# Second attention's scores as 32-row matmuls on two PSUM banks in turn

## The chip, the cores and the metric

One Trainium2 chip, all 8 cores, one launch of one program. The metric is the device time of the slowest core in microseconds. The cores don't talk to each other: cores 0 to 3 work on the first sequence of the batch and cores 4 to 7 on the second, and each core finishes a quarter (256 tokens) of its sequence's output. Everything up to the last stage is computed by each core for all 1024 tokens of its sequence.

## The reference, cut to what matters

```python
x = x + xattn0(layernorm(x), ctx)      # 8 heads of 64, keys in 4 windows of 16, softmax, bias
x = x + ffn0(layernorm(x))             # one linear pair (no activation between) per 256-token group
x = x + xattn1(layernorm(x), ctx, ctx) # 16 heads of 16, 64 keys, sigmoid
x = x + soft_moe(layernorm(x))         # logits of 1024 slots, softmax over tokens and over slots, gelu

def xattn1(query, key, value):         # the part that the change touches
    q = (query @ Wq.T).reshape(B, L, 16, 16) * 0.25
    k = (key @ Wk.T).reshape(B, 64, 16, 16)
    v = (value @ Wv.T).reshape(B, 64, 16, 16)
    scores = sigmoid(einsum('blhd,bshd->bhls', q, k))
    o = einsum('bhls,bshd->blhd', scores, v).reshape(B, L, E)
    return o @ Wo.T
```

## The kernel before, in words

The 1024 tokens of a sequence are four groups of 256 (`g` 0 to 3), held in `xs`. For each group the kernel goes through four chains, named by letters: A (first attention), B (first feed-forward), C (second attention), D (the soft mixture). Each begins with a layer norm: `stats` and `aggr` on VectorE (L672, L682), `rstd` on GpSimd (L439, the reciprocal root is one slow `pow`, L445), `normed` on VectorE (L699), then `xT`: four transposes on TensorE (L916), a copy out by ScalarE as the high part (L511) and a subtraction by VectorE as the low part (L708).

Precise products are made of three matmuls in a reduced format: `split3` (L289 to L293) multiplies high by low, low by high and high by high into the same accumulator. Each operand therefore has a `_hi` tile (a rounded copy, ScalarE, L509) and a `_lo` tile (the rest, VectorE, L670).

The second attention, for a group: `query` (L1071) makes the 256x256 query projection in bank 2, and `query_out` splits it into `q_hi`, `q_lo`. Heads go in pairs: a pair has 32 rows (two heads of 16), so that 256 rows are 8 pairs, four in each 128-row half (`ct` 0 and 1). The keys of a pair, `kc`, are 32 rows by 128 columns (64 keys for each of its two heads, the other head's rows masked to zero). `sig.g.j` (L1084, j 0 to 3) makes the scores of pairs 2j and 2j+1 into bank 6 (j even) or 7 (j odd), each pair a 128x256 half of the bank; `sig_out.g.j` on ScalarE (L587) applies the sigmoid to the whole bank into `sig[j]`. So the banks are double buffered: `sig.g.j` waits for the sigmoid two steps back (`s_sig` of n - 1, L1098). `val.g.ct` (L1109) multiplies with the values, four pairs side by side as 32-column tiles, into bank 3, and waits for two sigmoids for each `ct` (L1111). `val_out` splits the result (`o_hi`, `o_lo`), `proj` (L1124) projects, and `proj_out` adds to `xs`.

The three products of `split3` are had in two ways. For groups 0 and 1 (`STACKED` is 2) SyncE copies the key tiles and the query tiles by DMA into `kw` and `q_stack`, where the three parts of a pair lie one under the other on 96 rows (L364 to L383: 12 transfers for the keys and 12 for each group), and one 96-row matmul gives a pair's scores (L1105). For groups 2 and 3 the keys are padded: `spread_keys` (GpSimd two memsets L485, ScalarE four copies L576, VectorE four casts L822) writes each pair's 32 rows into 128 rows that are otherwise zero (`kz_hi`, `kz_lo`), and `split3` runs on all 128 rows (L1102).

Other lines that the text names: `heads_k` (L958 to L968) computes with 64 rows, two heads in turn on rows 0 to 63 and 64 to 127 and on two banks; `project_ctx` (L935 to L941) has 128 rows and the same moving width; `fuse` (L1042 to L1053) multiplies the two weights of the feed-forward; `ffn` (L1055) applies them; `se` transposes the slot embeddings through bank 7, and `se_out` (L814 to L817) leaves `se_hi`, `se_lo`; `bias`, `bias_sum` (L414 to L437) are GpSimd's sums for the feed-forward's bias; `L_part` (L1139) are the first logits of the last stage.

The order of the work is written out by hand: `ORDER` (L50 to L83) is one list of steps, and each engine runs, of this list, the steps that it has a part in, in that order. An instruction that waits holds up everything behind it on its engine. Around the change TensorE's order is: `sig.0.0`, `fuse.3.0`, `ffn.2`, `sig.0.1`, `fuse.3.1`, `sig.0.2`, `fuse.3.2`, `sig.0.3`, `val.0.0`, `xT.C.2`, `sig.1.0`, `val.0.1`, `fuse.3.3`, `xT.B.3`, `proj.0`, `sig.1.1`, `query.2`, `sig.1.2`, `ffn.3`, `sig.1.3`, `val.1.0`, `sig.2.0`, `sig.2.1`, `val.1.1`, `sig.2.2`, `sig.2.3`, `xT.C.3`, `xT.D.0`, `proj.1`, `query.3`, `val.2.0`, `val.2.1`, `sig.3.0`, `sig.3.1`, `proj.2`, `sig.3.2`, `sig.3.3`, `val.3.0`, `val.3.1`, `xT.D.1`, `proj.3`. ScalarE's for group 3: `sig_out.3.0`, `normed_out.D.1` (`xn_hi`), `sig_out.3.1`, `sig_out.3.2`, `sig_out.3.3`.

Of the kernel before, what the change touches and what calls it, by code (L numbers as in the profile page):

```python
# [50 lines left out]
warm keys keys_out stats.A.0 aggr.A.0 rstd.A.0 values normed.A.0 fuse.0.0 heads_k values_out stats.A.1 aggr.A.1 heads_k_out bias.0.0  # L51
fuse.0.1 xT.A.0 xT_out.A.0 rstd.A.1 heads_v normed.A.1 scores.0 heads_v_out scores_max.0 bias.0.1 fuse.0.2 bias.0.2 scores_out.0
bias.0.3 bias_sum.0.0 bias_sum.0.1 stats.A.2 xT.A.1 fuse.0.3 aggr.A.2 stats.A.3 softmax.0 softmax_sum.0 xT_out.A.1 softmax_rec.0
heads_v_lo rstd.A.2 zsplit.0 l1_keys softmax_out.0 probsT.0 csplit.0 scores.1 probsT_out.0 wqo attend.0 fuse.1.0 normed.A.2
scores_max.1 scores_out.1 fuse.1.1 attend_out.0 softmax.1 xT.A.2 aggr.A.3 bias.1.0 bias.1.1 bias.1.2 bias.1.3 stats.B.0 aggr.B.0
squares.0 softmax_sum.1 l1_keys_out softmax_rec.1 softmax_out.1 xT_out.A.2 fuse.1.2 squares.1 probsT.1 scores.2 rstd.A.3 rstd.B.0
normed.B.0 probsT_out.1 xT.B.0 scores_max.2 scores_out.2 softmax.2 normed.A.3 softmax_sum.2 attend.1 fuse.1.3 xT_out.B.0
attend_out.1 stats.B.1 wqo_lo se_scale xT.A.3 softmax_rec.2 xT_out.A.3 ffn.0 aggr.B.1 bias_sum.1.0 rstd.B.1 l1_values ffn_out.0
scores.3 csplit.1 softmax_out.2 stats.C.0 probsT.2 l1_values_out probsT_out.2 fuse.2.0 scores_max.3 se.0 aggr.C.0 scores_out.3
softmax.3 normed.B.1 attend.2 rstd.C.0 normed.C.0 softmax_sum.3 xT.C.0 softmax_rec.3 attend_out.2 xT_out.C.0 softmax_out.3 se_out.0  # L60
bias_sum.1.1 bias.2.0 xT.B.1 query.0 probsT.3 zsplit.1 xT_out.B.1 se.1 bias.2.1 se_out.1 stats.B.2 bias.2.2 ffn.1 ffn_out.1 se.2
query_out.0 bias.2.3 bias_sum.2.0 stats.C.1 probsT_out.3 fuse.2.1 fuse.2.2 aggr.C.1 rstd.C.1 aggr.B.2 rstd.B.2 fuse.2.3 se_out.2
normed.C.1 xT.C.1 normed.B.2 bias_sum.2.1 attend.3 xT_out.C.1 se.3 attend_out.3 xT.B.2 query.1 csplit.2 se_out.3 bias.3.0 xT_out.B.2
sig.0.0 fuse.3.0 stats.B.3 zsplit.2 ffn.2 sig_out.0.0 query_out.1 ffn_out.2 aggr.B.3 stats.C.2 aggr.C.2 spread_keys bias.3.1 sig.0.1
bias.3.2 bias.3.3 fuse.3.1 sig_out.0.1 sig.0.2 sig_out.0.2 fuse.3.2 sig.0.3 sig_out.0.3 val.0.0 rstd.C.2 normed.C.2 rstd.B.3 xT.C.2
sig.1.0 normed.B.3 xT_out.C.2 val.0.1 bias_sum.3.0 fuse.3.3 xT.B.3 sig_out.1.0 val_out.0.1 xT_out.B.3 proj.0 proj_out.0 sig.1.1
csplit.3 bias_sum.3.1 query.2 stats.D.0 zsplit.3 sig_out.1.1 sig.1.2 ffn.3 sig_out.1.2 sig.1.3 aggr.D.0 query_out.2 val.1.0
sig_out.1.3 sig.2.0 rstd.D.0 ffn_out.3 sig_out.2.0 sig.2.1 stats.C.3 aggr.C.3 rstd.C.3 normed.D.0 val.1.1 normed.C.3 sig_out.2.1
normed_out.D.0 val_out.1.1 sig.2.2 sig_out.2.2 sig.2.3 sig_out.2.3 xT.C.3 xT.D.0 xT_out.C.3 proj.1 query.3 proj_out.1 val.2.0 w2.0
xT_out.D.0 stats.D.1 w2.1 query_out.3 aggr.D.1 val.2.1 val_out.2.1 rstd.D.1 w2.2 normed.D.1 sig.3.0 sig_out.3.0 sig.3.1  # L70
normed_out.D.1 sig_out.3.1 proj.2 sig.3.2 sig_out.3.2 sig.3.3 proj_out.2 sig_out.3.3 stats.D.2 aggr.D.2 rstd.D.2 val.3.0 val.3.1
xT.D.1 val_out.3.1 xT_out.D.1 normed.D.2 normed_out.D.2 proj.3 xT.D.2 L_part.0.0 proj_out.3 stats.D.3 L_part.1.0 aggr.D.3 L_part.0.1
rstd.D.3 xT_out.D.2 L_part.2.0 normed.D.3 normed_out.D.3 xT.D.3 L_part.1.1 xT_out.D.3 L_part.0.2 L_part.0.3 L_part.1.2 L_part.2.1
L_part.2.2 L_part.1.3 L_out.0 L_part.2.3 T.0 L_out.1 L_out.2 L.3 T_out.0 T.1 T_out.1 L_out.3 L.4 L_out.4 L.5 T.2 L_out.5 S.0 T_out.2
# [4 lines left out]
expert.1.2 expert.1.3 hidden.2.0 expert_out.1.3 S_out.3 hidden_out.2.0 hidden.2.1 hidden_out.2.1 hidden.2.2 hidden_out.2.2
hidden.2.3 own_split.0 hidden_out.2.3 expert.2.0 expert.2.1 hidden.3.0 hidden_out.3.0 expert.2.2 expert.2.3 own_split.1 hidden.3.1  # L80
hidden_out.3.1 own_sumT expert_out.2.3 hidden.3.2 hidden_out.3.2 hidden.3.3 expert.3.0 own_sumT_out expert.3.1 expert.3.2
hidden_out.3.3 expert.3.3 combine.0 expert_out.3.3 combine.1 combine.2 combine.3 finish
# [18 lines left out]
def build(nc, x, packed, wq0T, wk0, wv0, wo0, bo, fw, fb2, wkv1T, wqo1T, slot, w1, w2, out):  # L101
    es = ExitStack()
    with es:
# [227 lines left out]
        def _(sp):  # L331
# [23 lines left out]
            for k in range(WPARTS):
                load_w(1, k)
            sp.dma_start(wqo_f[:, :], wqo1T).then_inc(in_qo, 16)
            sp.dma_start(slot_s[:, :], slot).then_inc(in_slot, 16)

            def fuse(g, k):  # L360
                if g + 2 < GROUPS:
                    load_w(g + 2, k)

            def l1_keys():  # L364

                sp.wait_ge(kc_hid, 1)
                sp.wait_ge(kc_lod, 1)
                for i in range(4):
                    for s, src in enumerate((kc_hi, kc_hi, kc_lo)):
                        sp.dma_start(f(kw[PC * s:PC * (s + 1), :]).rearrange("p (c i n) -> p c i n", c=KT, i=4)[:, :, i, :],  # L370
                                     f(src[PC * i:PC * (i + 1), :]).rearrange("p (c n) -> p c n", c=KT)).then_inc(kw_in, 16)
# [946 lines left out]
```

## Time and profile before

| | |
|---|---|
| runs | 232.75 us median of 3 (231.03 to 233.32) |
| the profiled execution's own time | 231.73 us |
| its span on the slowest core (core 4) | 229.9 us |
| spans of the cores | 227.3 to 229.9 us |
| TensorE busy | 210.4 us, 91% |
| VectorE, ScalarE, GpSimd busy | 140.4, 101.2, 83.6 us |
| the last chain, shares | TensorE 55%, VectorE 22%, ScalarE 9%, DMA 7% |

The profile is of one execution. Its times start at the first instruction of a core. Matmuls overlap: a single one is shown with its whole latency (0.28 us), and what one costs in a stream is the distance between two starts. An fp32 matmul stands as two records (a step of `fuse` has 4 matmuls and 8 records, `heads_k` 16 and 32). "Idle before" in a row says how long the engine had nothing and what ended that.

### The profile page before, as it was taken

The page shows a single profiled execution, that of the slowest core. Times are in us where ns is not written, and L with a number is a line of the kernel's source. Part 1 is how long each engine was busy: PE and PEld are TensorE (multiplying, and loading weights), DVE is VectorE, ACT ScalarE, POOL GpSimd, SP SyncE. Part 2 cuts the span into 40 slices and gives each one's busy share as a digit, 9 for nine tenths or more (in the row PEclk, how much of TensorE's full clock was granted, in tenths as well). Part 3 has the DMA queues.
Part 4 walks back from the last instruction along what each step waited for, and adds up shares of the span by engine and source line. Part 5 has one row for each costly group of instructions (what it writes and reads, how often), then busy time and mean ns, then how long its engine had stood idle before and what let it go on. Part 6 is the DMA issues. An engine that isn't in the chain of part 4 may idle for free.

```text
span 229.9 us, 3927 instructions; the slowest of 8 cores (227.3 to 229.9 us)
## 1 busy us (share of the span) xinstructions
PE 210.4 (91%) x1536; PEld 192.0 (83%) x1536; DVE 140.4 (61%) x269; ACT 101.2 (44%) x177; POOL 83.6 (36%) x92
## 2 busy tenths in 40 slices
PE   8559999967959999999889999999999999999995
PEld 8457879855859997887778878999999999999994
DVE  0041368889887969777765545467779456473711
ACT  2000225532343454467544877957746352343310
POOL 3016839898488989445623000000002080000000
PEclk9855589999999999999999999999999999999999
DMA  5999999735000424050013000000000000000001
GB/s 154 283 192 315 350 334 329 259 111 188 18 1 20 102 57 102 0 184 3 0 46 141 0 3 0 0 3 0 0 3 1 0 3 0 3 0 0 4 0 46
DMA packets 7653, 18.71 MB, mean 81 GB/s; under 512 B 1105, under 2 KB 3793, under 8 KB 7250
## 3 DMA queue, kind: packets, MB, share of 16 engines
q1 hardware_dynamic: 7058, 16.75, 23.1%
q10 hardware_dynamic: 576, 1.70, 3.2%
q8 instruction: 12, 0.20, 0.3%
q14 instruction: 7, 0.06, 0.1%
HBM read 16.23 MB, written 0.26 MB: 72 GB/s over the span
## 4 chain that ended last, share of the span: by engine, by line
PE 55%; DVE 22%; ACT 9%; DMA 7%; issue 4%; POOL 2%; SPq 1%; DVEq 0%; ACTq 0%
PE psum L291 13%; PE psum L293 12%; PE psum L292 12%; PE psum L1050 8%; DMA w12r<-in_fw 7%; ACT ef L606 4%; DVE e_lo L670 4%; DVE small L838 3%; DVE lnA L704 2%; PE psum L927 2%; DVE top L873 2%; POOL small L445 2%; DVE lnB L704 2%; PE psum L966 2%; ACT e_hi L509 1%
## 5 line engine op out<-in xcount | busy, mean ns | idle before, releaser
L1050 PE MATMUL psum<-w12r 128*128 128x256 f32 x128 | 33.7, 415 | 3.0 <-DMA w12r<-in_fw 3.0
L1050 PEld LDWEIGHTS psum<-w12r 128*128 128x128 f32 x128 | 25.5, 208 | 7.1 <-DMA w12r<-in_fw 3.1
L479 POOL TENSOR_TENSOR w_lo<-w_f,w_hi 128x512 fp32r<-128x512 f32 x4 | 5.1, 1290 | 51.9 <-ACT w_hi L509 51.9
L291 PE MATMUL psum<-e_lo,xn_hi 128*128 128x256 f32 x64 | 18.4, 287 | 0.0
L291 PE MATMUL psum<-w_lo,h_hi 128*128 128x256 f32 x64 | 18.3, 286 | 0.0
L291 PE MATMUL psum<-slT_lo,w_hi 128*128 128x256 f32 x64 | 18.3, 286 | 0.0
L292 PE MATMUL psum<-slT_hi,w_lo 128*128 128x256 f32 x64 | 18.1, 283 | 0.0
L292 PE MATMUL psum<-e_hi,xn_lo 128*128 128x256 f32 x64 | 18.1, 283 | 0.0
L293 PE MATMUL psum<-slT_hi,w_hi 128*128 128x256 f32 x64 | 18.1, 283 | 0.0
L293 PE MATMUL psum<-w_hi,h_hi 128*128 128x256 f32 x64 | 18.1, 283 | 0.0
L293 PE MATMUL psum<-e_hi,xn_hi 128*128 128x256 f32 x64 | 18.1, 283 | 0.0
L292 PE MATMUL psum<-w_hi,h_lo 128*128 128x256 f32 x64 | 18.1, 283 | 0.0
L422 POOL TENSOR_TENSOR prod<-w12r,pack 128x512 f32<-128x512 f32 x16 | 16.4, 1044 | 3.7 <-DMA w12r<-in_fw 2.9
L680 DVE BATCH_NORM_STATS2 small<-xs 128x6 f32<-128x256 f32 x32 | 11.9, 414 | 7.4 <-DMA xs<-in_x 7.2
L636 ACT ACTIVATE hf<-psum 128x512 f32<-128x512 f32 x16 | 9.6, 598 | 15.2 <-PE psum L293 15.2
L291 PE MATMUL psum<-xTD_lo,se_hi 128*128 128x256 f32 (+1 forms) x44 | 15.3, 349 | 0.1
L293 PE MATMUL psum<-xTD_hi,se_hi 128*128 128x256 f32 (+1 forms) x44 | 14.6, 332 | 0.0
L292 PE MATMUL psum<-xTD_hi,se_lo 128*128 128x256 f32 (+1 forms) x44 | 14.6, 332 | 0.0
L445 POOL TENSOR_TENSOR small<-small 128x2 f32<-128x2 f32 x16 | 11.7, 728 | 6.3 <-DVE small L697 5.3
L861 DVE CAST h_hi<-hf 128x512 fp32r<-128x512 f32 x16 | 7.7, 483 | 10.2 <-ACT hf L636 10.1
L670 DVE TENSOR_TENSOR e_lo<-psum,e_hi 128x1024 fp32r<-128x1024 f32 x8 | 9.6, 1221 | 7.1 <-ACT e_hi L509 7.1
L606 ACT ACTIVATE ef<-psum,small 128x1024 f32<-128x1024 f32 x8 | 8.9, 1116 | 10.3 <-DVE small L838 10.3
(206 smaller groups left out, 645.3 us busy)
## 6 DMA issues: line engine op xcount, KB each, us to landing
w12r<-in_fw SPq DMA_DIRECT2D x16, 512.0 KB, 16.3
w_f<-in_w SPq DMA_DIRECT2D x2, 1024.0 KB, 4.9
xs<-in_x SPq DMA_DIRECT2D x4, 256.0 KB, 17.2
slot_s<-in_slot SPq DMA_DIRECT2D x1, 1024.0 KB, 19.0
q_stack<-q_hi SPq DMA_DIRECT2D x16, 64.0 KB, 2.0
wk0s<-in_wk ACTq DMA_DIRECT2D x1, 512.0 KB, 7.1
wv0s<-in_wv ACTq DMA_DIRECT2D x1, 512.0 KB, 9.9
wq0s<-in_wq0T SPq DMA_DIRECT2D x1, 512.0 KB, 9.5
```

Of the source, the lines that this page charges most:

```text
L291: nc.tensor.matmul(outp, lhs[0], rhs[1], start=start, stop=False, skip_group_check=True)
L292: nc.tensor.matmul(outp, lhs[1], rhs[0], start=False, stop=False, skip_group_check=True)
L293: return nc.tensor.matmul(outp, lhs[0], rhs[0], start=False, stop=stop, skip_group_check=True)
L422: g_.tensor_tensor(pair_of(prod[:, 2 * k * D:2 * (k + 1) * D]), pair_of(w2k), packs["b1"][:, g * OC + 2 * k:g * OC + 2 * k + 2].unsqueeze( ...
L445: g_.tensor_tensor(sc["rs" + ch], sc["ve" + ch], sc["mhalf"][:, 0:2], ALU.pow).then_inc(rs_ready[ch], 1)
L606: a_.activation(ef[m % 3][:, :], pair(("L", m)), ACT.Exp, bias=sc["ncol"][:, m:m + 1], accum_out=sc["zcol"][:, m:m + 1]).then_inc(l_exp, 1)
L636: a_.activation(hf[j % 2][:, :], bank[4 + j % 2], ACT.Gelu).then_inc(g_act, 1)
L670: v_.tensor_tensor(dst, src, f(hi), ALU.subtract).then_inc(done, 1)
L680: v_.bn_stats(sc["bn" + ch][:, 6 * u:6 * u + 6], xs[:, (2 * g + u) * D:(2 * g + u + 1) * D]).then_inc(bn_done[ch], 1)
L704: v_.tensor_scalar(lnx[ch][:, u * D:(u + 1) * D], xs[:, (2 * g + u) * D:(2 * g + u + 1) * D], sc["mv" + ch][:, 2 * u:2 * u + 1], sc["rs" + ...
L861: v_.tensor_copy(h_hi[j][:, :], hf[j % 2][:, :]).then_inc(g_hi, 1)
L1050: last = mm(bank[5][:, m * D:(m + 1) * D], w12r[g % 2][:, w1c + m * P:w1c + (m + 1) * P], w12r[g % 2][:, w2c:w2c + D], start=c == 0 and m ...
```

## The change

Scores of all four groups are made in one way, with the keys and the queries where they are. `sig` has two steps for a group instead of four. A step (`half`) takes the pairs of two 32-row strips, both `ct` halves, in 12 matmuls of 32 rows, 128 columns and 256 moving columns; strips and banks 6 and 7 alternate from one matmul to the next. `kw`, `q_stack`, `kz`, their transfers, memsets, copies and casts are gone. A sigmoid now holds strip i's pairs of both `ct`, so `val` waits for all four sigmoids of a group, and a sigmoid of group g waits for both `val` steps of group g - 1.

```diff
-            def sig_(g, j):
-
-                n = 4 * g + j
-                if g >= STACKED:
-                    pe_.wait_ge(q_lod, g + 1)
-                    pe_.wait_ge(kz_done, 8)
-                elif j < 2:
-                    pe_.wait_ge(q_in[g % 2][j], 6 * 16 * (g // 2 + 1))
-                if n == 0:
-                    pe_.wait_ge(kw_in, 12 * 16)
+            def sig_(g, half):
+
+                pe_.wait_ge(q_lod, g + 1)
+                if g == 0 and half == 0:
+                    pe_.wait_ge(kc_lod, 1)
                     pe_.wait_ge(x_ready["B"], GROUPS)
-                elif n == 1:
                     pe_.wait_ge(se_lod, 4)
                 else:
-                    pe_.wait_ge(s_sig, n - 1)
-                for i in range(2):
-                    m = 2 * j + i
-                    if g >= STACKED:
-                        last = split3(bank[6 + j % 2][:, i * GT:(i + 1) * GT], both(kz_hi, kz_lo, m * P, P),
-                                      both(q_hi[g % 2], q_lo[g % 2], m // 4 * GT, GT), True, True)
-                        continue
-                    last = mm(bank[6 + j % 2][:, i * GT:(i + 1) * GT], kw[0:3 * PC, m * P:(m + 1) * P],
-                              q_stack[g % 2][0:3 * PC, m * GT:(m + 1) * GT], start=True, stop=True, skip_group_check=True)
-                last.then_inc(s_psum, 1)
+                    pe_.wait_ge(s_sig, 4 * g + 2 * half)
+                for ct in range(KT):
+                    for n, (keys, q) in enumerate(((kc_hi, q_lo), (kc_lo, q_hi), (kc_hi, q_hi))):
+                        for i in range(2):
+                            rows = slice(PC * (2 * half + i), PC * (2 * half + i + 1))
+                            last = mm(bank[6 + i][:, ct * GT:(ct + 1) * GT], keys[rows, ct * P:(ct + 1) * P],
+                                      q[g % 2][rows, ct * GT:(ct + 1) * GT], start=n == 0, stop=n == 2, skip_group_check=True)
+                            if ct == KT - 1 and n == 2:
+                                last.then_inc(s_psum, 1)
 
             def val(g, ct):
 
-                pe_.wait_ge(s_sig, 4 * g + 2 * ct + 2)
+                pe_.wait_ge(s_sig, 4 * g + 4)
...
-                              sig[m // 2][:, m % 2 * GT:(m % 2 + 1) * GT], start=True, stop=True, skip_group_check=True)
+                              sig[i][:, ct * GT:(ct + 1) * GT], start=True, stop=True, skip_group_check=True)
```

On ScalarE:

```diff
             def sig_(g, j):
                 n = 4 * g + j
                 act.wait_ge(s_psum, n + 1)
                 if g >= 1:
-                    act.wait_ge(o_part, 2 * g - 1 + j // 2)
+                    act.wait_ge(o_part, 2 * g)
```

Waits are added before a tile is written again: ScalarE's `xT` copy for what read the tile last (`sc_psum`, `b_out` or `q_psum` of g), its `pT_hi` copy for `a_out` of g, VectorE's `normed` for `xT_psum` of the group before, GpSimd's last sum of a group (g of 2 and more) for `z_lod` of g - 1, and SyncE for `l1_psum` of 2 ahead of the last weights. `kc_hi` and `kc_lo` move to another place in SBUF. SyncE's loads become steps of `ORDER` (`ld_...`), each where it was issued before, in the same sequence.

TensorE's order around the change is now: `sig.0.0`, `fuse.3.0`, `ffn.2`, `fuse.3.1`, `sig.0.1`, `fuse.3.2`, `val.0.0`, `xT.C.2`, `sig.1.0`, `val.0.1`, `fuse.3.3`, `xT.B.3`, `proj.0`, `query.2`, `sig.1.1`, `ffn.3`, `val.1.0`, `sig.2.0`, `val.1.1`, `sig.2.1`, `xT.C.3`, `xT.D.0`, `proj.1`, `query.3`, `val.2.0`, `val.2.1`, `sig.3.0`, `proj.2`, `sig.3.1`, `val.3.0`, `val.3.1`, `xT.D.1`, `proj.3`. ScalarE's keeps its order: for group 3 `sig_out.3.0`, `normed_out.D.1`, `sig_out.3.1`, `sig_out.3.2`, `sig_out.3.3`.

## Rows read from the trace of the kernel before

**Rows 1.** Span and mean granted clock of each core, the slowest core

```profile
...
core 4: 229.9 us, clock 0.955
...
```

**Rows 2.** TensorE's waits, the longest: us in total, times, longest us

```profile
...
PE psum L1050 <- DMA w12r<-in_fw: 3.0, 1, 3.0
...
```

**Rows 3.** Timeline of TensorE: start us, us, line, form, count [idle <-releaser]

```profile
...
80.34 0.40 PE L1105 MATMUL psum<-q_stack,kw 96*128 96x256 f32 x2
...
92.32 0.66 PE L927 MATMUL psum<-pack,lnB 128*128 128x128 f32 x4
93.52 0.38 PE L291 MATMUL psum<-wqo_lo,o_hi 128*128 128x256 f32 x1 [0.54 <-DVE o_lo L670]
...
99.22 0.64 PE L1120 MATMUL psum<-sig,vc 128*32 128x256 f32 x8
99.79 0.38 PE L291 MATMUL psum<-q_lo,kz_hi 128*128 128x256 f32 x1
100.01 0.28 PE L292 MATMUL psum<-q_hi,kz_lo 128*128 128x256 f32 x1
...
101.20 0.28 PE L293 MATMUL psum<-q_hi,kz_hi 128*128 128x256 f32 x1
101.41 0.64 PE L1120 MATMUL psum<-sig,vc 128*32 128x256 f32 x8
...
107.34 1.07 PE L1120 MATMUL psum<-sig,vc 128*32 128x256 f32 x16
108.82 0.39 PE L291 MATMUL psum<-q_lo,kz_hi 128*128 128x256 f32 x1 [0.41 <-DVE q_lo L670]
...
113.13 0.36 PE L291 MATMUL psum<-q_lo,kz_hi 128*128 128x256 f32 x1 [0.46 <-ACT sig L592]
...
114.01 1.40 PE L1120 MATMUL psum<-sig,vc 128*32 128x256 f32 x16
...
116.85 0.39 PE L291 MATMUL psum<-wqo_lo,o_hi 128*128 128x256 f32 x1 [0.85 <-DVE o_lo L670]
...
```

**Rows 4.** Timeline of TensorE on core 4, full-row and 64-row matmuls

```profile
...
11.13 3.68 PE L939 MATMUL psum<-hcT,wv0s 128*128 128x64 f32 x16 [1.13 <-DMA wv0s<-in_wv]
...
21.47 3.68 PE L966 MATMUL psum<-kT,wq0s 64*128 64x64 f32 x32
...
```

**Rows 5.** The same of core 2

```profile
...
20.15 2.00 PE L966 MATMUL psum<-kT,wq0s 64*128 64x64 f32 x32
...
```

**Rows 6.** Timeline of ScalarE, 111 to 115 us

```profile
...
111.87 0.63 ACT L509 ACTIVATE xn_hi<-lnD 128x512 fp32r<-128x512 f32 x1 [1.43 <-DVE lnD L704]
112.41 1.07 ACT L592 ACTIVATE sig<-psum 128x512 f32<-128x512 f32 x2
114.12 0.60 ACT L592 ACTIVATE sig<-psum 128x512 f32<-128x512 f32 x1 [0.64 <-PE psum L293]
...
```

**Rows 7.** Timeline of VectorE, 79 to 112 us

```profile
...
79.86 0.73 DVE L816 SCALAR_TENSOR_TENSOR se_lo<-psum,small,se_hi 128x512 fp32r<-128x512 f32 x1
...
86.17 1.20 DVE L822 CAST kz_lo<-kc_lo 32x256 fp32r<-32x256 f32 x4
...
88.47 3.80 DVE L704 TENSOR_SCALAR lnB<-xs,small 128x256 f32<-128x256 f32 x2 [0.28 <-POOL small L445]
...
110.13 1.71 DVE L704 TENSOR_SCALAR lnD<-xs,small 128x256 f32<-128x256 f32 x2 [0.21 <-POOL small L445]
...
```

**Rows 8.** Timeline of GpSimd, 80 to 91 us

```profile
...
80.71 0.94 POOL L485 MEMSET kz_hi<- 128x1024 f32 x1
...
88.41 2.36 POOL L429 TENSOR_TENSOR prod<-prod 128x1024 f32<-128x1024 f32 x1
...
```

**Rows 9.** Transfers into the stacked queries: ns min/median/max, first and last start

```profile
...
L382 SPq DMA_DIRECT2D q_stack<-q_hi x16: 585/597/606, 73.4 to 90.1; - x16
...
```

**Rows 10.** Busy us by engine, clock, DMA of two stretches of core 2

```profile
...
61.20:64.50 3.30, 1.11 (x9) 0.87 (x9) 3.04 (x7) 1.44 (x5) 2.65 (x4) 1.00 0.01 2
64.60:68.00 3.40, 3.40 (x16) 3.40 (x17) 1.50 (x3) 0.48 (x1) 3.33 (x4) 0.50 0.02 5
...
```

More of the change, by code:

```diff
@@ L43 @@
 WARM_UP = 12
-STACKED = 2
 WPARTS = 4
 ORDER = """
[L51 to L74, printed above, removed]
@@ L79 @@
[L79 to L82, printed above, removed]
+ld_pack ld_q0 ld_x.0 ld_w.0.0 ld_x.1 ld_w.0.1 ld_w.0.2 ld_w.0.3 ld_x.2 ld_x.3 ld_b2 ld_kv1 ld_w.1.0 ld_w.1.1 ld_w.1.2 ld_w.1.3
@@ new lines @@
+ld_qo ld_slot warm keys keys_out stats.A.0 aggr.A.0 rstd.A.0 values normed.A.0 fuse.0.0 ld_w.2.0 heads_k values_out stats.A.1
+aggr.A.1 heads_k_out bias.0.0 fuse.0.1 ld_w.2.1 xT.A.0 xT_out.A.0 rstd.A.1 heads_v normed.A.1 scores.0 heads_v_out
+scores_max.0 bias.0.1 fuse.0.2 ld_w.2.2 bias.0.2 scores_out.0 bias.0.3 bias_sum.0.0 bias_sum.0.1 stats.A.2 xT.A.1 fuse.0.3
+ld_w.2.3 aggr.A.2 stats.A.3 softmax.0 softmax_sum.0 xT_out.A.1 softmax_rec.0 heads_v_lo rstd.A.2 zsplit.0 l1_keys
+softmax_out.0 probsT.0 csplit.0 scores.1 probsT_out.0 wqo attend.0 fuse.1.0 ld_w.3.0 normed.A.2 scores_max.1 scores_out.1
@@ new lines @@
+scores_max.3 se.0 aggr.C.0 scores_out.3 softmax.3 normed.B.1 attend.2 rstd.C.0 normed.C.0 softmax_sum.3 xT.C.0 softmax_rec.3
+attend_out.2 xT_out.C.0 softmax_out.3 se_out.0 bias_sum.1.1 bias.2.0 xT.B.1 query.0 probsT.3 zsplit.1 xT_out.B.1 se.1 bias.2.1
+se_out.1 stats.B.2 bias.2.2 ffn.1 ffn_out.1 se.2 query_out.0 bias.2.3 bias_sum.2.0 stats.C.1 probsT_out.3 fuse.2.1 fuse.2.2
+aggr.C.1 rstd.C.1 aggr.B.2 rstd.B.2 fuse.2.3 se_out.2 normed.C.1 xT.C.1 normed.B.2 bias_sum.2.1 attend.3 xT_out.C.1 se.3
@@ new lines @@
+attend_out.3 xT.B.2 query.1 csplit.2 se_out.3 bias.3.0 xT_out.B.2 sig.0.0 fuse.3.0 stats.B.3 zsplit.2 ffn.2 sig_out.0.0
+query_out.1 ffn_out.2 aggr.B.3 stats.C.2 aggr.C.2 bias.3.1 bias.3.2 bias.3.3 fuse.3.1 sig_out.0.1 sig.0.1 sig_out.0.2 fuse.3.2
+sig_out.0.3 val.0.0 rstd.C.2 normed.C.2 rstd.B.3 xT.C.2 sig.1.0 normed.B.3 xT_out.C.2 val.0.1 bias_sum.3.0 fuse.3.3 xT.B.3
+sig_out.1.0 val_out.0.1 xT_out.B.3 proj.0 proj_out.0 csplit.3 bias_sum.3.1 query.2 stats.D.0 zsplit.3 sig_out.1.1 sig.1.1
+ffn.3 sig_out.1.2 aggr.D.0 query_out.2 val.1.0 sig_out.1.3 sig.2.0 rstd.D.0 ffn_out.3 sig_out.2.0 stats.C.3 aggr.C.3 rstd.C.3
@@ new lines @@
+normed.D.0 val.1.1 normed.C.3 sig_out.2.1 normed_out.D.0 val_out.1.1 sig.2.1 sig_out.2.2 sig_out.2.3 xT.C.3 xT.D.0 xT_out.C.3
+proj.1 query.3 proj_out.1 val.2.0 w2.0 xT_out.D.0 stats.D.1 w2.1 query_out.3 aggr.D.1 val.2.1 val_out.2.1 rstd.D.1 w2.2
+normed.D.1 sig.3.0 sig_out.3.0 normed_out.D.1 sig_out.3.1 proj.2 sig.3.1 sig_out.3.2 proj_out.2 sig_out.3.3 stats.D.2 aggr.D.2
+rstd.D.2 val.3.0 val.3.1 xT.D.1 val_out.3.1 xT_out.D.1 normed.D.2 normed_out.D.2 proj.3 xT.D.2 L_part.0.0 proj_out.3 stats.D.3
@@ L355, in _ @@
[L355 to L371, printed above, removed]
```

112 lines of the change are left out of this document (50 added, 62 removed).

## The prediction

> **What bounds the kernel now.** I read the cores first. They agree within 3 us, and the slowest, which I follow, has a span of 229.9 us and a mean granted clock of 0.955 [rows 1]. The reader is to see that no die stands apart. The page's busy shares come next: TensorE 91%, VectorE 61%, ScalarE 44%. TensorE's waits are few: the longest is one of 3.0 us for first weights [rows 2]. So from 31 us on TensorE's own order of work is nearly the path, and what is added to it, or delays it, reaches the end. The stage of the change lies at 80 to 117 us. Its timeline shows four short waits of TensorE (0.54, 0.41, 0.46 and 0.85 us), none for a transfer [rows 3].
>
> **What goes.** The 24 transfers into the stacked queries cost SyncE 0.6 us each, 14.4 us, and the 12 for the keys about as much each; their last issue is at 90.1 us [rows 9] and TensorE never waits for one, so they are worth nothing. GpSimd's two memsets (0.94 us each) [rows 8], ScalarE's four copies and VectorE's four casts (1.20 us) [rows 7] go too. The casts fill the time in which VectorE would wait for GpSimd's `rstd.C.2` before `normed.C.2` (idle before the next step only 0.28 us). What comes behind, `normed.B.3`, takes 3.80 us for two instructions while GpSimd's sums run beside it [rows 7, 8]; those sums stay behind `rstd.B.3`, so this stays. Gain between 0 and 1.2 us; I take 0. If a part of it comes, it shows only where TensorE waits for VectorE.
>
> **What the scores cost on TensorE.** Before: groups 0 and 1 have 8 matmuls each, groups 2 and 3 have 24, 64 in all. Between 100.01 and 101.20 us ten steps take 1.19 us, 0.119 each [rows 3], so 64 cost 7.6 us. After: 24 for each group, 96 in 8 blocks of 12, alternating between two strips of 32 rows and two banks. Nothing here shows 32-row matmuls. The nearest rows are `heads_k`: 64-row ones that alternate between two row halves and two banks. 32 of them take 3.68 us at a clock of 0.50 [rows 4], where full-row ones of the same moving width, 16 of them, take 3.68 us as well. On core 2 at full clock 32 take 2.00 us, that is (2.00 - 0.27)/31 = 0.056 each or 0.112 a pair [rows 5]. Two row strips thus load and run side by side. Bounds for a block: six pairs of 0.119, 0.71 us, or twelve single ones, 1.43 us. I take 0.71, by the nearest rows.
>
> The Trainium skill ("TensorE: Matmul & The Clock Gate", LDWEIGHTS) says that a weight load costs its columns, whatever the number of rows: a 32x128 load is no shorter than a 128x128 one. If those loads also queued, a block would cost 1.43 us; rows 4 and 5 speak against the queue and not against the rule.
>
> To that comes the change of tile shape. After the last full-array matmul at 101.20 us the 32-column ones begin 0.21 later and not 0.119; behind them the first full one is followed after 0.22 and not 0.12 (99.79 to 100.01) [rows 3]. So each border costs about 0.1 before and 0.1 behind it, 0.2. A lone block is 0.2 + 0.71 + 0.15 to 0.2 = 1.1 us. The skill ("TensorEngine Tiling (Array Packing)", Tiling Modes) has it that a change of tiling mode drains the array; the trace agrees, with the 0.21 for 0.119. Ten new borders are 1.5 us (bounds 0 and 2), so the stream alone is 5.7 + 1.5 - 7.6 = -0.4 us. It is not the stream that decides.
>
> **The waits that it adds.** I carry the offset D, after minus before, along TensorE's order.
> - `sig.0.0` now writes bank 7 and waits for the last `se_lo`, which ends at 80.6 us [rows 7], where before it began at 80.34 [rows 3]: D = 0.3. Its two blocks cost 2 x 1.06 for 8 x 0.119: D = 1.45. `sig.1.0` is 0.9 for 0.34: D = 1.95 at `xT.B.3` (92.32).
> - `proj.0` waited 0.54 us for `o_lo` [rows 3]. VectorE, freed by `normed.B.3` at D = 1.1 only, has it ready now. The wait is absorbed: D = 1.35.
> - `sig.1.1`, 1.1 for 3 x 0.24: D = 1.7 at `val.1.0`. Its wait for all four sigmoids of group 1 is hidden by `ffn.3` (1.9 us).
> - `sig.2.0`, 0.9 for 1.62 us: D = 1.0 at `val.1.1` (101.41).
> - Now the sigmoids of group 2 wait on ScalarE for `val.1.1`, and `sig.2.1` waits for two of them instead of being one bank behind. From the first matmul of `val.1.1`: 0.6 us until it is done, 1.1 for two sigmoids, 0.1 to TensorE, so 1.85 for 0.57: D = 2.3. Queued behind on ScalarE are `xn_hi` and `o_hi`, hence `o_lo` and `proj.1`.
> - `sig.2.1`, 0.9 for 1.53: D = 1.7. `proj.1` and `query.3` wait 0.2 for that queue: D = 1.95 at `sig.3.0` (108.82).
> - The second sigmoid of group 3 is queued behind `xn_hi`, which waits for `normed.D.1` (1.71 us for two) [rows 6, 7]; this chain starts at `proj.1` and moves with D. Before, `sig.3.3` started behind it at 113.13; now all of `sig.3.1` does, at D = 1.95, that is 115.1. The matmuls that filled this gap have moved behind it.
> - Its last matmul starts 0.7 later. The third sigmoid starts 0.32 behind it (the row at 114.12 stands so behind the last matmul at 113.80), two take 1.07 [rows 6], 0.1 to TensorE: `val.3` starts at 117.3 for 114.01. It needed two sigmoids less before, and paid 1.40 for 1.07 us in the block, as the last one came late [rows 3]. D = 3.3 - 0.3 = 3.0 at `proj.3` (116.85).
> Behind `proj.3` everything hangs on the chain that starts there, so D stays 3.0.
>
> The other added waits (ScalarE's, VectorE's and GpSimd's before they overwrite a tile, SyncE's before the last weights) are on work that stands earlier in TensorE's own order than what releases the waiting instruction, so nothing is queued behind them longer: 0, at most some hundredths each. The loads keep their order.
>
> **The clock.** From 113.5 to 117 us TensorE would have one block of scores in 3.4 us. On core 2 a stretch with 1.11 us of work in 3.30 stood before 3.4 us at a granted clock of 0.50 (1.2 for 2.4 GHz) [rows 10]. Such a fall over dense matmuls costs at most half of 3.4, 1.7 us. Part of it would fall on waiting, so I take 0.9 us (0 to 1.7).
>
> Sum: 3.0 + 0.9 = +3.9 us. The profiled execution took 231.73 us (span 229.9 and 1.8 around it), so 235.6. The median of the runs is 232.75, 1.0 above it, so I forecast 236.7 us.
>
> **Rivals.** (a) *The strips don't run side by side* (32-row loads queue, as one may read the skill's rule): 8 blocks of 1.43. For: no 32-row row exists here. Against: rows 4 and 5. Seven of the eight lie on the path, + 7 x 0.71 = 5: 241.7 us. Chance 0.12. (b) *Not slower*: the new waits are hidden. It is one mechanism: VectorE's chain up to `normed.B.3` is what sets the stage, and the 1.2 us of casts ahead of it come free. Place: 86.2 to 92.3 us. It decides if `rstd.C.2` on GpSimd, with the memsets gone, ends before the casts did; then the chain is up to 1.2 us earlier, the stalls of 0.54, 0.46 and 0.85 us swallow as much of the blocks' extra, and with 3.0 - 1.2 - 1.85 the kernel stays at 232.7. Against: the later waits (`sig.2.1`, `val.3`) stand on ScalarE and not on this chain. Chance 0.2. (c) *The clock doesn't fall*: 3.0 alone, 235.8; 0.2 within the forecast's own case. (d) *It doesn't do what it says*: the pairs run, but each border costs twice, + 1.5: 238.2; 0.08.
>
> **The numbers.** Forecast with (c) 0.6, (b) 0.2, (a) 0.12, (d) 0.08. A measurement tells about 1% (2.3 us) here. Slower by over 1% is above 235.1 us: 0.9 of the forecast's case and all of (a) and (d), 0.74. Within 1%: the rest of the forecast's and most of (b), 0.21. Faster by over 1%: 0.05, were the chain freed and the blocks cheaper. The range reaches down to (b) and up to near (a): 232.5 to 240.5 us.
>
> **What would show it.** 32-row matmuls in pairs at 0.12 us, 48 pairs; a gap of about 1.2 us between `val.1.1` and `sig.2.1`; one of 1.5 us ahead of `sig.3.1` and one of 1.4 us behind it; no wait at `proj.0`; `proj.3` starting at about 119.8 us. It would be wrong if the matmuls start singly 0.12 apart, if `proj.3` stands before 118 us, or if the stage after it has taken the delay up.

## The result and the profile after

The changed kernel takes 236.81 us (median of 4 runs, 235.93 to 237.19) beside 232.33 us for the kernel before on the same chip (4 runs, 231.03 to 233.32): ratio 1.0191, 95% interval 1.0130 to 1.0251. A second measurement in more rounds (`e8_after_again`) gave 236.82 and 232.39 us, ratio 1.0194 (1.0163 to 1.0225). It is slower by 4.4 to 4.5 us; the forecast was 236.7. In some executions of any kernel here the cores of one die run at a lower clock and the time is some per cent longer, so every median and ratio in this text is of the other executions.

The slowest core of the profiled execution is now core 5 [rows 1 for before]:

```profile
...
core 5: 234.1 us, clock 0.933
...
```

TensorE's waits in the profile after (us in total, times, longest us). The wait for first weights [rows 2] has shrunk from 3.0 to 0.6 us; it lies ahead of the stage of the change, and is a matter of when the loads land in one execution: in `e8_after_again`, the same kernel, it is 4.5 us. What is new comes from ScalarE's sigmoids:

```profile
...
PE psum L1052 <- ACT sig L550: 2.8, 2, 1.4
...
PE psum L1068 <- ACT sig L550: 1.1, 1, 1.1
...
PE psum L1005 <- DMA w12r<-in_fw: 0.6, 1, 0.6
PE psum L288 <- DVE o_lo L628: 0.6, 2, 0.4
...
PE psum L1052 <- DVE q_lo L628: 0.4, 1, 0.4
...
PE psum L1052 <- DVE se_lo L776: 0.2, 1, 0.2
...
```

The timeline of TensorE after, core 5 (start us, us, line, form, count, idle before and releaser), which answers to [rows 3]. L1052 is `sig`, L1068 `val`, L882 the transposes, L288 to L290 `split3`:

```profile
...
79.03 0.39 PE L1052 MATMUL psum<-q_lo,kc_hi 32*128 32x256 f32 x2 [0.25 <-DVE se_lo L776]
79.23 0.31 PE L1052 MATMUL psum<-q_hi,kc_lo 32*128 32x256 f32 x2
79.34 0.31 PE L1052 MATMUL psum<-q_hi,kc_hi 32*128 32x256 f32 x2
...
92.79 0.60 PE L882 MATMUL psum<-pack,lnB 128*128 128x128 f32 x4
93.14 0.36 PE L288 MATMUL psum<-wqo_lo,o_hi 128*128 128x256 f32 x1
...
100.67 0.64 PE L1068 MATMUL psum<-sig,vc 128*32 128x256 f32 x8
102.66 0.39 PE L1052 MATMUL psum<-q_lo,kc_hi 32*128 32x256 f32 x2 [1.36 <-ACT sig L550]
...
110.51 0.38 PE L1052 MATMUL psum<-q_lo,kc_hi 32*128 32x256 f32 x2 [0.41 <-DVE q_lo L628]
...
114.81 0.39 PE L1052 MATMUL psum<-q_lo,kc_hi 32*128 32x256 f32 x2 [1.45 <-ACT sig L550]
...
115.48 0.31 PE L1052 MATMUL psum<-q_hi,kc_hi 32*128 32x256 f32 x2
116.93 1.44 PE L1068 MATMUL psum<-sig,vc 128*32 128x256 f32 x16 [1.15 <-ACT sig L550]
118.30 1.12 PE L882 MATMUL psum<-pack,lnD 128*128 128x128 f32 x4
119.79 0.58 PE L288 MATMUL psum<-wqo_lo,o_hi 128*128 128x256 f32 x1 [0.38 <-DVE o_lo L628]
120.17 0.42 PE L289 MATMUL psum<-wqo_hi,o_lo 128*128 128x256 f32 x1
120.39 0.41 PE L290 MATMUL psum<-wqo_hi,o_hi 128*128 128x256 f32 x1
...
```

The reader is to see four things: the 32-row matmuls start in pairs 0.12 us apart; `proj.0` at 93.14 has no wait; gaps of 1.36, 1.45 and 1.15 us stand where the halves wait for sigmoids; and from 120.17 us the matmuls of `split3` start 0.22 us apart and not 0.12, the engine at half clock (the clock itself stands in the stretches below).

ScalarE shows why (same columns). The first two sigmoids of group 2 start at 101.43, behind `val.1.1`, and in group 3 the second stands behind `xn_hi`, as in [rows 6]:

```profile
...
101.43 1.08 ACT L550 ACTIVATE sig<-psum 128x512 f32<-128x512 f32 x2 [2.67 <-PE psum L1068]
...
113.55 0.63 ACT L471 ACTIVATE xn_hi<-lnD 128x512 fp32r<-128x512 f32 x1 [1.45 <-DVE lnD L664]
114.09 0.58 ACT L550 ACTIVATE sig<-psum 128x512 f32<-128x512 f32 x1
115.79 1.08 ACT L550 ACTIVATE sig<-psum 128x512 f32<-128x512 f32 x2 [1.13 <-PE psum L1052]
```

Four stretches of core 5 after (us, busy us by engine with counts, granted clock, DMA share, GB/s). In the last two TensorE does 1.54 us of work in 3.40, and then has 6.8 us at a clock of 0.50, over the dense matmuls of `proj.3` and behind:

```profile
...
100.40:103.80 3.40, 2.04 (x28) 1.32 (x27) 2.34 (x9) 2.25 (x5) 1.70 (x3) 1.00 0.92 287
103.80:107.20 3.40, 3.40 (x18) 3.40 (x17) 1.14 (x2) 2.94 (x6) 2.14 (x3) 0.51 0.03 12
114.10:117.50 3.40, 1.54 (x24) 1.20 (x28) 1.45 (x7) 1.65 (x4) 1.97 (x2) 1.00 0.02 5
117.50:124.30 6.80, 6.42 (x37) 5.25 (x29) 3.47 (x7) 2.42 (x4) 1.27 (x1) 0.50 0.00 0
...
```

In the profiled execution of before no core's clock falls between 70 us and the last microseconds. After, it falls between 99 and 109 us on four cores (3.4 us each) and between 113 and 125 us on seven (6.8 us each).

To compare places I count each core's times from its first matmul of `query.1` (78.80 us on core 4 before, 77.08 on core 5 after), since this matmul starts up to 5 us earlier on one core than on another. The table has the times that the cores share as long as their clock hasn't fallen, and the offset D, after minus before, beside the forecast. For `proj.3` after it adds to `val.3` the 2.52 us that follow on core 1, whose clock is full there; the last row is the median of all cores, falls included:

| place | before | after | D | forecast |
|---|---|---|---|---|
| `sig.0.0` | 1.54 | 1.95 | 0.41 | 0.3 |
| `val.0.0` | 9.70 | 11.24 | 1.54 | 1.45 |
| `xT.B.3` | 13.52 | 15.70 | 2.18 | 1.95 |
| `proj.0` | 14.72 | 16.06 | 1.34 | 1.35 |
| `val.1.0` | 20.42 | 22.10 | 1.68 | 1.7 |
| `val.1.1` | 22.61 | 23.58 | 0.97 | 1.0 |
| scores behind `val.1.1` | 23.18 | 25.58 | 2.40 | 2.3 |
| `xT.C.3` | 24.72 | 26.48 | 1.76 | 1.7 |
| `sig.3.0` | 30.03 | 32.01 | 1.98 | 1.95 |
| `val.3` | 35.22 | 38.43 | 3.21 | 3.3 |
| `proj.3` at full clock | 38.05 | 40.95 | 2.90 | 3.0 |
| last instruction | 151.18 | 156.08 | 4.9 | 3.9 |

### The profile page after: what moved, and what is told of

Read it like the earlier page. It is cut to its first block, busy times and chain, and to the rows that moved or that the text cites. A ratio compares the mean times of both kernels' runs of the same rounds, so it can differ in the third digit from the quotient of the medians.

```text
span 234.1 us, 3963 instructions; the slowest of 8 cores (231.0 to 234.1 us)
## 1 busy us (share of the span) xinstructions
PE 214.8 (92%) x1568; PEld 195.3 (83%) x1568; DVE 141.0 (60%) x265; ACT 99.0 (42%) x173; POOL 81.7 (35%) x90
## 4 chain that ended last, share of the span: by engine, by line
PE 56%; DVE 21%; ACT 9%; DMA 6%; issue 5%; POOL 2%; SPq 1%; DVEq 0%; ACTq 0%
PE psum L288 13%; PE psum L290 12%; PE psum L289 12%; PE psum L1005 8%; DMA w12r<-in_fw 6%; ACT ef L564 4%; DVE e_lo L628 4%; DVE small L793 3%; PE psum L1052 3%; PE psum L882 3%; DVE lnA L664 2%; DVE top L828 2%; PE psum L1068 2%; PE psum L921 2%; POOL small L413 1%
## 5 line engine op out<-in xcount | busy, mean ns | idle before, releaser
L288 PE MATMUL psum<-e_lo,xn_hi 128*128 128x256 f32 x64 | 18.3, 287 | 0.0
L288 PE MATMUL psum<-w_lo,h_hi 128*128 128x256 f32 x64 | 18.3, 286 | 0.0
L288 PE MATMUL psum<-slT_lo,w_hi 128*128 128x256 f32 x64 | 18.3, 285 | 0.0
L290 PE MATMUL psum<-w_hi,h_hi 128*128 128x256 f32 x64 | 18.1, 283 | 0.0
L290 PE MATMUL psum<-e_hi,xn_hi 128*128 128x256 f32 x64 | 18.1, 283 | 0.0
L290 PE MATMUL psum<-slT_hi,w_hi 128*128 128x256 f32 x64 | 18.1, 283 | 0.0
L288 PE MATMUL psum<-xTD_lo,se_hi 128*128 128x256 f32 (+1 forms) x44 | 15.7, 356 | 0.2 <-DVE e_lo L628 0.2
L550 ACT ACTIVATE sig<-psum 128x512 f32<-128x512 f32 x16 | 9.1, 596 | 13.7 <-PE psum L1052 9.9
L290 PE MATMUL psum<-xTD_hi,se_hi 128*128 128x256 f32 (+1 forms) x44 | 14.7, 335 | 0.0
```

The costliest lines, as they stand in the source:

```text
L288: nc.tensor.matmul(outp, lhs[0], rhs[1], start=start, stop=False, skip_group_check=True)
L290: return nc.tensor.matmul(outp, lhs[0], rhs[0], start=False, stop=stop, skip_group_check=True)
L550: a_.activation(sig[j][:, :], bank[6 + j % 2], ACT.Sigmoid, scale=DH1 ** -0.5).then_inc(s_sig, 1)
```

## The experiments

None of these kernels leaves out part of the computation; `e2_keep_busy`, `e4_side_work_back` and `e9_keep_busy_again` add work whose results nothing reads. My theory: no matmul costs more; two banks make a half wait for the sigmoids of the half before, and what these waits leave idle lets the clock fall. Rivals: the form of the matmuls (strips that run one behind the other, dearer borders between tile shapes), and removed side work that had been covering something.

**Do the strips run side by side?** `e1_strip_by_strip` puts the six matmuls of a strip in one run, then the six of the other.

```diff
-                for ct in range(KT):
-                    for n, (keys, q) in enumerate(((kc_hi, q_lo), (kc_lo, q_hi), (kc_hi, q_hi))):
-                        for i in range(2):
+                for i in range(2):
+                    for ct in range(KT):
+                        for n, (keys, q) in enumerate(((kc_hi, q_lo), (kc_lo, q_hi), (kc_hi, q_hi))):
```

> The changed kernel with one edit: within a block the six matmuls of the first strip come first and then the six of the second, instead of in turn. My theory: two strips run side by side only where they stand next to each other in the order, so the starts come 0.12 us apart one by one, a block takes 1.43 us instead of 0.71, and of the eight blocks those ahead of a wait that another engine ends are partly hidden: 3 to 5 us above the changed kernel (240 to 242 us). Rival: the matmul queue of a strip runs ahead of the order, so that the second strip starts at once: same as the changed kernel, 236.8 us.

Measured: 240.39 us, ratio 1.0345 (1.0292 to 1.0397). Its first block, TensorE's timeline on core 1:

```profile
...
81.29 0.35 PE L1052 MATMUL psum<-q_lo,kc_hi 32*128 32x256 f32 x1 [0.25 <-DVE se_lo L776]
81.49 0.27 PE L1052 MATMUL psum<-q_hi,kc_lo 32*128 32x256 f32 x1
81.60 0.27 PE L1052 MATMUL psum<-q_hi,kc_hi 32*128 32x256 f32 x1
81.61 0.39 PE L1052 MATMUL psum<-q_lo,kc_hi 32*128 32x256 f32 x2
81.83 0.28 PE L1052 MATMUL psum<-q_hi,kc_lo 32*128 32x256 f32 x2
81.95 0.28 PE L1052 MATMUL psum<-q_hi,kc_hi 32*128 32x256 f32 x2
82.07 0.28 PE L1052 MATMUL psum<-q_lo,kc_hi 32*128 32x256 f32 x1
82.19 0.28 PE L1052 MATMUL psum<-q_hi,kc_lo 32*128 32x256 f32 x1
82.31 0.28 PE L1052 MATMUL psum<-q_hi,kc_hi 32*128 32x256 f32 x1
...
```

Twelve matmuls now start at nine times, most of them 0.12 us apart, where the change has six: 1.02 us from the first start to the last for 0.67. The order has its price, but a block is not fully serial: `val.0.0`, behind two blocks, stands at 11.90 and not 11.24, 0.33 later for each. That is half of the 0.71 that I gave to a serial block; my theory, that strips overlap only as neighbours in the order, is wrong by the other half. The whole kernel lies 3.6 us above the change, in the range that I expected, but eight blocks at 0.33 make only 2.6. On each of its cores the clock falls at 105 to 113 us, for 3.4 or 6.8 us, and on four again at 119 to 129 us; how much of the rest is the clock's I haven't taken apart.

**Did the removed side work count?** `e4_side_work_back` adds to the changed kernel GpSimd's memsets, ScalarE's copies, VectorE's casts and 24 of the transfers at their old places.

```diff
+            def spread_keys():
+                pool.wait_ge(sc_psum, GROUPS)
+                for t in (kz_hi, kz_lo):
+                    g_.memset(f(t[:, :]), 0.0).then_inc(kz_zero, 1)
...
+                    v_.tensor_copy(kz_rows(kz_lo, i), kc_rows(kc_lo, i)).then_inc(kz_done, 1)
...
+                        sp.dma_start(f(q_stack[g % 2][PC * s:PC * (s + 1), :]).rearrange("p (c i n) -> p c i n", c=KT, i=4)[:, :, i, :],
```

> The changed kernel with removed side work put back, its results not read: GpSimd's two memsets, ScalarE's four copies and VectorE's four casts into the padded key tiles at their old place in the order, and the 24 transfers into the stacked queries (not the 12 of the keys). Theory: this work was hidden, so its removal gave nothing: 236.8 us, within 0.7. Rival: the removal gave up to 1.2 us, and the changed kernel would have been slower by that: 238 us.

Measured: 237.13 us, ratio 1.0205 (1.0156 to 1.0254), the same as the change; `val.1.0` stands at 22.10, as without it. The side work was worth nothing, and covered nothing. The 12 transfers for the keys were not put back, and for them this is not shown.

**Are the waits enough?** `e3_waits_alone` gives the kernel before the order and the waits of the change in all groups, and keeps its own matmuls.

```diff
-                    act.wait_ge(o_part, 2 * g - 1 + j // 2)
+                    act.wait_ge(o_part, 2 * g)
...
-                    pe_.wait_ge(s_sig, n - 1)
+                    pe_.wait_ge(s_sig, 4 * g + 2 * half)
...
-                pe_.wait_ge(s_sig, 4 * g + 2 * ct + 2)
+                pe_.wait_ge(s_sig, 4 * g + 4)
```

> The kernel before with its own matmuls (stacked for groups 0 and 1, padded for groups 2 and 3), its transfers and padding, but with the changed kernel's order of steps and waits: scores in two halves that each wait for both sigmoids before them, sigmoids of a group behind both val steps of the group before, val behind all four sigmoids. Theory: the waits make the loss, not the 32-row matmuls: 3 us of waits, and the clock falls behind them as in the changed kernel: 235.5 to 237.5 us, with waits of 1.2 us or more ahead of sig.2.1, sig.3.1 and val.3. Rival: the borders and the 32-row form cost it: 232 to 233.5 us here.

Measured: 240.38 us, ratio 1.0336 (1.0283 to 1.0389), a miss: the expected range ended at 237.5. TensorE's timeline, core 5:

```profile
...
81.47 0.71 PE L1102 MATMUL psum<-q_stack,kw 96*128 96x256 f32 x4 [1.28 <-DMA q_stack<-q_hi]
...
94.15 0.71 PE L1102 MATMUL psum<-q_stack,kw 96*128 96x256 f32 x4 [3.25 <-issue]
...
```

A half of groups 0 and 1 waits here for all twelve transfers of stacked queries, which the change doesn't have: the first gap names a transfer, and the second, longer one names nothing ("issue"), so that its cause is only inferred from the same wait. The kernel mixed two causes and decides nothing for these groups. From `val.1.0` to `proj.3`, where there are no such transfers, it took 20.2 us, before 17.6 and after 18.9 (at full clock, by the table).

So `e5_waits_in_2_and_3` has the change's order and waits in groups 2 and 3 alone:

```diff
-                    act.wait_ge(o_part, 2 * g - 1 + j // 2)
+                    act.wait_ge(o_part, 2 * g if g >= STACKED else 2 * g - 1 + j // 2)
...
+                    pe_.wait_ge(s_sig, 4 * g + 2 * j)
...
-                pe_.wait_ge(s_sig, 4 * g + 2 * ct + 2)
+                pe_.wait_ge(s_sig, 4 * g + 4 if g >= STACKED else 4 * g + 2 * ct + 2)
```

> The kernel before, with the changed kernel's halves and waits in groups 2 and 3 alone; groups 0 and 1, whose stacked queries come by transfers that e3 made late, keep their old order and waits. Theory: from val.1.0 to proj.3 the distance grows from 17.6 us to about 20.2 us (e3 showed 20.2), with the waits ahead of sig.2.1, sig.3.1 and val.3, and nothing before it moves: 2.5 us, 234.8 us, plus what the clock loses. Rival: the stage ahead carries the loss and this one alone gives under 1 us: 233 us.

Measured: 235.23 us, ratio 1.0134 (1.0099 to 1.0169). TensorE's waits on core 7:

```profile
...
PE psum L289 <- ACT sig L590: 2.7, 3, 1.4
...
```

D is 0 at `val.1.0`, 2.79 at `proj.3` and 2.77 at the end, with no fall of the clock from 100 to 125 us on any core. With the old matmuls the waits alone cost 2.8 us. The change has D = 1.68 at `val.1.0`, from its blocks and borders in groups 0 and 1, and only 1.2 more at `proj.3` (2.90). The difference, 1.6 us of the 2.8, I put down to its shorter blocks. One thing here goes against my theory: the waits are as long as the change's (the longest 1.4 us), and yet no clock fell. A wait of this length is not enough for a fall.

**What does the clock cost?** `e2_keep_busy`, and with more rounds `e9_keep_busy_again` beside `e8_after_again` on one chip, put 23 unread full-row matmuls into the gaps:

```diff
+            def busy(n):
+                for _ in range(n):
+                    mm(bank[5][:, 0:GT], kc_hi[:, 0:P], q_hi[0][:, 0:GT], start=True, stop=True, skip_group_check=True)
...
+                if half == 1 and g >= 2:
+                    busy(7 if g == 2 else 10)
...
+                if (g, ct) == (3, 0):
+                    busy(6)
```

> The changed kernel with 23 additional full-row matmuls (128x256, results never read, into bank 5) placed where TensorE waits: 7 ahead of sig.2.1, 10 ahead of sig.3.1, 6 ahead of val.3. Theory: about a third of the loss is the granted clock, which falls to 0.50 for 3.4 to 10 us on every core after these waits; with work in them it stays at 1.0 in 100 to 122 us, and the kernel is at 234.7 to 235.5 us, 1.3 to 2 us under the changed one, though TensorE does more. Rival: the loss is the waits alone and the clock's fall is hidden behind the chain of the other engines: 236.8 us or, with the additional work, up to 237.5.

> The changed kernel itself, unchanged, beside the next kernel on the same chip, since the clock's share was left open: 236.8 us before. Every theory expects 236 to 237.5 here, with the clock at 0.50 for 3.4 us at 100 to 107 us on some cores and for 6.8 us at 114 to 124 us on most.

> The changed kernel with 23 unread matmuls of 128x256 ahead of group 2's second sigmoid block, group 3's second block and group 3's first gated product. Theory (the clock's falls after the thin stretches cost 1.5 to 2 us of the run's time): 1.5 to 2 us below the kernel without them on the same chip, 234.5 to 235.5. Rival (the falls only take over what another core or a later stage would have lost, so that the run's time does not move): within 0.7 us of it.

`e2_keep_busy` gave 236.21 us, above the 234.7 to 235.5 that I expected, ratio 1.0165 (1.0100 to 1.0229), whose interval holds the change's own 1.0191: inconclusive by itself. The second pair decides: 236.82 us, ratio 1.0194 (1.0163 to 1.0225), without the extra matmuls, 235.01 us, ratio 1.0108 (1.0074 to 1.0142), with them. The kernel that does more work is 1.8 us faster by the medians and 2.0 by the ratios. Three stretches of core 0 of `e9_keep_busy_again`, columns as above, over the place where the change has its thin one and behind it:

```profile
...
110.00:113.40 3.40, 2.98 (x33) 2.34 (x35) 1.83 (x7) 2.02 (x4) 1.98 (x2) 1.00 0.00 0
113.40:116.80 3.40, 2.54 (x29) 1.81 (x22) 1.89 (x4) 1.15 (x2) 0.00 (x0) 1.00 0.00 0
116.80:120.20 3.40, 3.40 (x31) 3.40 (x30) 2.63 (x9) 1.23 (x2) 1.80 (x2) 1.00 0.47 140
...
```

On all eight cores the clock is 1.00 from 76 to 130 us; D is 2.77 at `proj.3`, 0.1 less than the change at full clock, and 2.74 at the end. In `e8_after_again` D at the end is 3.8 and 3.9 on the two cores whose only fall there lasts 3.4 us, 4.5 to 5.0 on the three with one of 6.8 us, and 5.9 on the two that also fell at 103 us. (The eighth, which fell for 3.4 us twice, has 5.1.) So, against the 2.74, one fall of 3.4 us at 115 us costs about 1.1 us and one of 6.8 about 2.0. An earlier one can cost more: core 1 of the first profile after, whose only fall lies at 105.6 to 109.0 us, has D = 4.2 at the end, 1.4 more.

**Is it the banks?** If the waits are the cause, more banks must take it away. `e7_banks_4_5` is the change with the second halves of groups 2 and 3 in banks 4 and 5, which are free there. It also changes ScalarE's order: `o_hi` ahead of the sigmoids of group 2, `xn_hi` behind those of group 3.

```diff
+        def strip_bank(g, j):
+            return bank[(6, 7, 4, 5)[j] if g >= 2 else 6 + j % 2]
...
-                    pe_.wait_ge(s_sig, 4 * g + 2 * half)
+                    pe_.wait_ge(s_sig, 4 * g if g >= 2 else 4 * g + 2 * half)
```

> The changed kernel, with the second halves of groups 2 and 3 written to banks 4 and 5, so that they wait for no sigmoid of the first half, and ScalarE's order as in e6 (o_hi first, xn_hi last). Theory: the waits ahead of sig.2.1 and sig.3.1 (1.4 us each) are gone and the one ahead of val.3 shrinks; query.3 stands 1.2 us sooner, proj.3 about 2 us sooner, and the clock falls on fewer cores: 234 to 234.8 us. Rival: VectorE's chain to xT.C.3 and the sigmoids ahead of val.3 end the waits all the same, and it stays over 236 us.

Measured: 234.06 us, ratio 1.0071 (1.0037 to 1.0105). On the six cores whose clock doesn't fall in the stage D is 1.15 at `proj.3` and 1.1 at the end. The waits for banks are gone; what is left came with groups 0 and 1 (1.68 at `val.1.0`). TensorE's and then ScalarE's timeline on core 0:

```profile
...
102.76 0.66 PE L881 MATMUL psum<-pack,lnC 128*128 128x128 f32 x4 [1.25 <-DVE lnC L663]
...
110.92 0.38 PE L1054 MATMUL psum<-q_lo,kc_hi 32*128 32x256 f32 x2
...
113.06 1.07 PE L1070 MATMUL psum<-sig,vc 128*32 128x256 f32 x16 [1.16 <-ACT sig L549]
...
109.15 1.09 ACT L549 ACTIVATE sig<-psum 128x512 f32<-128x512 f32 x2 [0.24 <-PE psum L1054]
...
112.89 0.63 ACT L470 ACTIVATE xn_hi<-lnD 128x512 fp32r<-128x512 f32 x1
...
```

These rows say where the gain comes from. In group 2 the gap of 1.36 us has gone, but `xT.C.3` waits 1.25 for `lnC` in its place: D there is 1.66 for 1.76, so the banks gave 0.1, and of the 1.2 us that I expected at `query.3` next to nothing came. Nearly all of the gain is the gap of 1.45 us ahead of `sig.3.1`. That one, too, need not be the banks': the two sigmoids of the first half are over at 110.24, before `sig.3.1` starts at 110.92, now that they don't stand behind `xn_hi`. By these rows two banks would have done in group 3 with ScalarE's new order alone. No run has the order without the banks, so `e7_banks_4_5` shows that the waits for sigmoids are the cause, but not that four banks are the remedy.

`e6_four_strips` leaves groups 0 and 1 as before, and makes groups 2 and 3 in one block of 24 matmuls on four strips and four banks, without padding. It has the same new order on ScalarE, and on TensorE `xT.D.1` ahead of `val.3`. `e10_four_strips_again` is the same kernel in more rounds.

```diff
+                    for ct in range(KT):
+                        for k, (keys, q) in enumerate(((kc_hi, q_lo), (kc_lo, q_hi), (kc_hi, q_hi))):
+                            for i in range(4):
+                                rows = slice(PC * i, PC * (i + 1))
+                                last = mm(strip_bank(g, i)[:, ct * GT:(ct + 1) * GT], keys[rows, ct * P:(ct + 1) * P],
+                                          q[g % 2][rows, ct * GT:(ct + 1) * GT], start=k == 0, stop=k == 2, skip_group_check=True)
```

> A version that may beat both: the kernel before with groups 0 and 1 stacked as they are, and groups 2 and 3 scored by 32-row matmuls on all four strips at once into four banks (6, 7, 4, 5; banks 4 and 5 are free by then), one block of 24 for a group; no padded keys, no memsets, copies or casts; o_hi ahead of the sigmoids of group 2, xn_hi behind those of group 3, xT.D.1 ahead of val.3. Theory: a block of 24 costs 0.7 us and its borders for 2.9, one wait for the four sigmoids is left in group 3 behind proj.2, and xT.C.3 still waits for VectorE: 0.5 us gained at xT.C.3 and 1.5 to 2 more at proj.3: 230 to 231.3 us. Rival: the waits for four sigmoids in a row (2.1 us) eat it and the clock falls: 232.5 to 234.

> The kernel before with groups 2 and 3 on four strips and four banks in one block of 24, a second time and in more rounds, since it lay only 0.7% under the kernel before: 230 to 231.3 us, ratio 0.990 to 0.997. A gain of chance alone would show as a ratio whose interval holds 1.

Measured: 230.26 us, ratio 0.9930 (0.9891 to 0.9968), and again 231.12 us, ratio 0.9946 (0.9907 to 0.9985). Both intervals lie under 1: this version is 1.2 to 1.6 us faster than the kernel before. How much of that the new orders alone would give is not shown. TensorE's timeline of the second, core 1:

```profile
...
101.37 0.39 PE L1076 MATMUL psum<-q_lo,kc_hi 32*128 32x256 f32 x4
101.59 0.29 PE L1076 MATMUL psum<-q_hi,kc_lo 32*128 32x256 f32 x4
101.71 0.29 PE L1076 MATMUL psum<-q_hi,kc_hi 32*128 32x256 f32 x4
...
103.76 0.66 PE L907 MATMUL psum<-pack,lnC 128*128 128x128 f32 x4 [1.41 <-DVE lnC L689]
...
112.20 0.66 PE L907 MATMUL psum<-pack,lnD 128*128 128x128 f32 x4 [0.23 <-DVE lnD L689]
112.89 1.07 PE L1107 MATMUL psum<-sig,vc 128*32 128x256 f32 x16
115.39 0.39 PE L286 MATMUL psum<-wqo_lo,o_hi 128*128 128x256 f32 x1 [1.43 <-DVE o_lo L655]
...
```

Four matmuls start together every 0.12 us, and a whole group takes six steps where before took 24. Most of what that saves is met by waits that stood behind it: for `lnC` (1.41) and for `o_lo` (1.43, before 0.85 [rows 3]). From `query.1` to `proj.3` it takes 35.71 us (before 38.05), to the end 148.82 (151.18), so 2.4 us less in the profiled execution; the runs show half to two thirds of it. A part may be the clock's: in the profile of `e6_four_strips` it falls for 3.4 us at 100 to 105 us on two of the eight cores, and `proj.3` stands 1.6 us later on them. Why the rest doesn't show I haven't settled.

## Why the prediction was right

Time, range and sign hold, and the chain of waits is the one forecast; one term, the clock, was mis-sized. By its own steps:

- *What goes is worth 0 (bounds 0 to 1.2).* Right: `e4_side_work_back` puts it back for no change.
- *A block is 0.71 us plus borders of 0.1 each.* Right for the pairs (79.23 to 79.34). The borders: D at `xT.B.3` came out at 2.18 and not 1.95, so the forecast was 0.23 too low over three blocks and the first wait (0.41 for 0.3). The sum for the stream alone takes ten borders at 1.5 us where its own 0.2 each makes 2.0, so that it should read +0.1 and not -0.4; the forecast doesn't use it.
- *`proj.0` absorbs its wait.* Right: no wait at 93.14, D = 1.34. `lnB` starts 1.1 us later than before (at 87.87 us on core 5 after, at 88.47 before [rows 7], each counted from its `query.1`), as in the forecast.
- *The new waits.* 1.36, 1.45 and 1.15 us for 1.2, 1.5 and 1.4; D at `proj.3` 2.90 for 3.0. `e5_waits_in_2_and_3` shows that they make 2.8 us alone, `e7_banks_4_5` that without the first two D is 1.15. The forecast had `proj.3` at about 119.8 us, and on core 5 it stands at 119.79; that is luck, since this core passes `query.1` 1.7 us earlier than core 4 before and has lost as much again to falls of the clock by then.
- *Behind `proj.3` D stays.* Right where the clock doesn't fall: 2.77 and 2.74 in `e9_keep_busy_again`.
- *The clock, +0.9 (0 to 1.7).* This term was mis-sized, and what it measured lies above its stated bound. The place was right, the fall at half clock over dense matmuls too, but it lasted 6.8 us on most cores and not 3.4, and on half of the cores another of 3.4 us stood between 99 and 109 us, behind the gap of 1.36 us. The length was taken from one row of core 2 [rows 10]; in the same profile before, the clock of cores 3 and 5 falls for 6.8 us (62.3 to 69.1 and 60.0 to 66.8 us). The term is 1.8 to 2.0 us by the runs and 2.0 to 2.2 by the trace.
- *The sum.* 2.9 + 1.9 = 4.8 for 3.9. The medians of the runs lie 4.4 to 4.5 apart, the ends in the profiled executions, counted from `query.1`, 4.9. The forecast of the difference is therefore 0.5 to 1.0 us short, and the clock's term is what it lacks. The forecast time lay only 0.1 under the medians because it starts from 232.75, and the kernel before took 232.33 and 232.39 beside the two measurements of the change: a part of the agreement is luck.

Rivals: serial strips (a) fell with the pairs and `e1_strip_by_strip`; (b), a free chain of VectorE, fell with D = 1.1 at `lnB` and with `e4_side_work_back`; dearer borders (d) are at most the 0.2 at `xT.B.3` and not 1.5; (c), the clock holding, didn't come by itself; `e9_keep_busy_again` brings it about by hand, and it then takes 235.0 us where (c) said 235.8.
